# A pairwise-attention recommender tower on one core: pair columns in six 352-column chunks a step, the tile loop written out, scores of two steps at once

**Trace summary.** One profiled execution on the slowest core, in us unless ns is written; L12 is line 12 of the kernel. 1 busy time (PEld: TensorE's weight loads), 2 busy tenths in 40 slices (PEclk: granted clock), 3 DMA queues, 4 the chain that ended last, 5 costly groups with the idle time before them and its releaser, 6 DMA issues.

```text
span 1392.4 us, 28714 instructions
## 1 busy us (share of the span) xinstructions
PE 1284.9 (92%) x10797; PEld 1028.3 (74%) x10797; DVE 1144.0 (82%) x890; ACT 1147.0 (82%) x1420; POOL 420.8 (30%) x286
## 2 busy tenths in 40 slices
PE   1499999999899996999979999899998999999997
PEld 1377777887678774787757777687776887778876
DVE  3488899988899895897968979889787987999974
ACT  2499999799887995779967899779986799987981
POOL 7586068201850048100482005820076000000000
PEclk9999999999999998999989999999999999999999
DMA  3210041103120031100312004210132102111001
GB/s 102 89 32 25 2 110 49 44 2 97 34 58 17 1 105 43 41 16 1 105 43 56 1 1 109 53 42 2 56 67 52 31 2 75 20 31 47 1 1 31
DMA packets 50296, 59.04 MB, mean 42 GB/s; under 512 B 9192, under 2 KB 43632, under 8 KB 49136
## 3 DMA queue, kind: packets, MB, share of 16 engines
q1 hardware_dynamic: 41696, 39.80, 10.6%
q0 software_dynamic: 8448, 17.32, 4.8%
q10 hardware_dynamic: 16, 0.00, 0.0%
HBM read 36.12 MB, written 17.31 MB: 38 GB/s over the span
## 4 chain that ended last, share of the span: by engine, by line
PE 84%; ACT 7%; issue 3%; another core or an unknown queue 2%; POOL 2%; DVE 1%; DMA 1%; SPq 0%; ACTq 0%; POOLq 0%; DVEq 0%
PE ring L615 21%; PE scores L635 18%; PE ring L620 12%; PE ring L622 12%; PE ring L621 12%; ACT xt L392 4%; PE ring L663 4%; PE ring L679 2%; PE ring L643 2%; POOL x_rows L328 2%; ACT inner_hi L360 1%; ACT fm L351 1%; PE scores L650 1%; DVE inner L460 0%
## 5 line engine op out<-in xcount | busy, mean ns | idle before, releaser
L351 ACT ACTIVATE fm<-ring,attn_b_sb 128x528 f32<-128x528 f32 x1024 | 706.7, 703 | 169.0 <-PE ring L615 110.6
L460 DVE TENSOR_TENSOR inner<-xt 128x1584 f32 (+5 forms) x512 | 624.9, 1253 | 66.0 <-ACT xt L392 37.7
L480 DVE TENSOR_TENSOR inner_lo<-inner,inner_hi 128x1584 fp32r<-128x1584 f32 (+1 forms) x256 | 431.5, 1686 | 103.8 <-ACT inner_hi L360 81.6
L620 PE MATMUL ring<-inner_hi,attn_wt_lo 128*128 128x264 f32 x1424 | 465.0, 327 | 38.3 <-ACT fm L351 26.6
L328 POOL DMA_INDIRECT x_rows<-in_tbl,ids_now x264 | 405.2, 1535 | 79.4 <-issue 78.1
L621 PE MATMUL ring<-inner_lo,attn_wt_hi 128*128 128x264 f32 x1424 | 408.5, 287 | 0.0
L622 PE MATMUL ring<-inner_hi,attn_wt_hi 128*128 128x264 f32 x1424 | 408.2, 287 | 0.0
L615 PE MATMUL ring<-inner,attn_wt 128*128 128x264 f32 x1248 | 353.3, 414 | 22.3 <-issue 15.2
L360 ACT CAST inner_hi<-inner 128x1584 fp32r<-128x1584 f32 (+1 forms) x256 | 360.2, 1407 | 5.5 <-DVE inner L460 5.5
L615 PEld LDWEIGHTS ring<-inner,attn_wt 128*128 128x128 f32 x1248 | 219.5, 192 | 157.5 <-issue 79.9
L620 PEld LDWEIGHTS ring<-inner_hi,attn_wt_lo 128*128 128x128 f32 x1424 | 272.6, 191 | 59.4 <-ACT fm L351 30.9
(11 more groups left out here) (44 smaller groups left out, 269.8 us busy)
## 6 DMA issues: line engine op xcount, KB each, us to landing
x_dram<-x_rows SPq DMA_DIRECT2D x8, 2112.0 KB, 7.9
x_fields<-x_dram SPq DMA_DIRECT2D x128, 128.0 KB
x_rows<-in_tbl,ids_now POOLq DMA_INDIRECT x264
attn_t<-attn_turned SPq DMA_DIRECT2D x28, 128.0 KB
w_sb<-in_W_top SPq DMA_DIRECT2D x2, 512.0 KB
x_fields<-in_r_gnn_feature SPq DMA_DIRECT2D x1, 512.0 KB
h<-in_W_top SPq DMA_DIRECT2D x1, 256.0 KB
ids_all<-in_ids SPq DMA_DIRECT2D x1, 132.0 KB, 2.6
```

The lines of the kernel that those rows point to most:

```text
L351: nc.scalar.activation(dst, banks(("sample", s * GROUPS + j))[:, :, 0:HALF], ACT.Relu, bias=attn_b_sb[:, 0:1]).then_inc(s_fm, 1)
L460: return nc.vector.tensor_tensor(dst.rearrange("d (g k f) -> d g k f", g=n, k=K), lo, hi, ALU.mult)
L480: nc.vector.tensor_tensor(inner_lo[:, s % 2, 0:n], inner[:, s % 2, NATIVES[s] * PAIRS:], inner_hi[:, s % 2, 0:n].bitcast(FP32), ALU.subtra ...
L620: nc.tensor.matmul(dst, attn_wt_lo[:], hi, start=True, stop=False)
```

**Old kernel.**

- time, median of 3 (range): 1355.03 us (1354.59 to 1355.73)
- span of the profiled execution: 1392.4 us
- TensorE matmul busy: 1284.9 us (92%), 10797 instructions
- TensorE weight load busy: 1028.3 us (74%)
- VectorE busy: 1144.0 us (82%), 890 instructions
- ScalarE busy: 1147.0 us (82%), 1420 instructions
- GpSimd busy: 420.8 us (30%)
- chain of work that ended last: PE 84%, ACT 7%, issue 3%

**Reference program.**

```python
inner = x[:, row] * x[:, col]                      # 1024 x 528 x 128
fm = relu(einsum('bpd,ad->bpa', inner, attn_W) + attn_b)
scores = einsum('ba,bpa->bp', gnn_feature, fm)
attn = softmax(scores, axis=1)
attn_output = einsum('bp,bpd->bd', attn, inner) * 100.0
z = concatenate([gnn_feature, attn_output], axis=1)
h = concatenate([z, r_gnn_feature], axis=1)
h = maximum(h @ W_top1 + b_top1, 0.0)
h = maximum(h @ W_top2 + b_top2, 0.0)
y = h @ W_top3
```

**Patch.** The pair columns of a step (four samples, now consecutive ones) are treated as one row of 2112 columns and cut into six chunks of 352, two to a ring slot, so a step has three slots and three relus of 704 columns. One chunk is native in 21 steps of a tile and two in 11 (5 and 4 in the first two steps of all); the rest is split. VectorE makes one product of all four samples, three steps ahead, into three `inner` buffers; `inner_hi` and `fm` have three buffers, `inner_lo` two. ScalarE rounds behind the first relu of a step. TensorE reduces scores for two steps at once, after every second step. There is no hardware loop: all 256 steps are written out and wait on constants. The transposed attention and the row fields of the pooling are laid out anew in quarters, the gathers read the indices in place and start by groups of eight fields, and the last tile's pooling has buffers of its own; the matmuls that fill TensorE's idle time at the end are fewer and float32.

```diff
-    NATIVES = [2 if s in range(4, 17, 2) else 1 for s in range(STEPS)]
-    SPLIT = GROUPS - min(NATIVES)
+    CHUNK = 352
+    SLOTS = 3
+    CHUNKS = 2 * SLOTS
+    NATIVE_2 = (2, 4, 5, 8, 9, 11, 12, 14, 15, 17, 18)
+    NATIVE = [2 if S % STEPS in NATIVE_2 else 1 for S in range(ALL)]
+    NATIVE[0], NATIVE[1] = 5, 4
+    SPLIT = CHUNKS - 1
+    INNER_BUFS, HI_BUFS, LO_BUFS, FM_BUFS = 3, 3, 2, 3
...
-    FIELDS_AT = (7, 9, 11, 13)
-    XT_AT, MLP_AT = (16, 18, 20, 22, 24), (17, 19, 21)
+    FIELDS_AT = (7, 10, 13, 16)
+    XT_AT = (18, 20, 22, 24, 26)
+    MLP_AT = (19, 21, 23)
...
-        def tiles(eng, body):
-
-            body(Tile(0, 0), False, True)
-            with eng.Fori(0, T - 2) as loop:
-                body(Tile(loop, 1), True, True)
-            body(Tile(0, T - 1), True, False)
...
+            def relu(S, j):
+                act.wait_ge(s_hidden, SLOTS * S + j + 1)
+                if j == 0 and S >= FM_BUFS:
+                    act.wait_ge(s_red, (S - FM_BUFS) // 2 + 1)
+                dst = fm[:, S % FM_BUFS, 2 * j * CHUNK:2 * (j + 1) * CHUNK].rearrange("p (h n) -> p h n", h=2)
+                nc.scalar.activation(dst, slot(("hidden", S, j))[:, :, 0:CHUNK], ACT.Relu,
                                      bias=attn_b_sb[:, 0:1]).then_inc(s_fm, 1)
...
+            for S in range(ALL):
+                t, s = divmod(S, STEPS)
+                relu(S, 0)
+                if s == EXP_AT and t > 0:
+                    exps(t - 1)
+                if S + 2 < ALL:
+                    round_inner(S + 2)
+                if s == SCALE_AT and t > 0:
+                    scale_attn(t - 1)
+                relu(S, 1)
+                relu(S, 2)
...
+            def product(S):
+                if S >= INNER_BUFS:
+                    dve.wait_ge(s_lo, S - INNER_BUFS + 1)
+                    dve.wait_ge(s_hidden, natives_slot(S - INNER_BUFS))
...
+                dst = inner[:, S % INNER_BUFS].rearrange("d (g k f) -> d g k f", g=GROUPS, k=K)
+                nc.vector.tensor_tensor(dst, a, b, ALU.mult).then_inc(s_inner, 1)
...
+            def hidden(S):
+                native = NATIVE[S]
+                pe.wait_ge(s_inner, S + 1)
+                for j in range(SLOTS):
+                    unit = ("hidden", S, j)
+                    claim(unit)
                     for h in range(2):
+                        c = 2 * j + h
+                        dst = slot(unit)[:, h, 0:CHUNK]
+                        if c < native:
+                            last = nc.tensor.matmul(dst, attn_wt[:], inner[:, S % INNER_BUFS, c * CHUNK:(c + 1) * CHUNK],
                                                     start=True, stop=True)
                             continue
+                        if c == native:
+                            pe.wait_ge(s_lo, S + 1)
+                        at = (c - native) * CHUNK
+                        hi, lo = inner_hi[:, S % HI_BUFS, at:at + CHUNK], inner_lo[:, S % LO_BUFS, at:at + CHUNK]
                         nc.tensor.matmul(dst, attn_wt_lo[:], hi, start=True, stop=False)
                         nc.tensor.matmul(dst, attn_wt_hi[:], lo, start=False, stop=False)
                         last = nc.tensor.matmul(dst, attn_wt_hi[:], hi, start=False, stop=True)
                     last.then_inc(s_hidden, 1)
...
+            def reduce_steps(S0):
...
+                pe.wait_ge(s_fm, SLOTS * (S0 + 2))
+                for S in (S0, S0 + 1):
+                    s = S % STEPS
+                    for h in range(2):
+                        for j in range(GROUPS):
+                            at = j * PAIRS + h * HALF
+                            last = nc.tensor.matmul(scores[I * j:I * j + I, h, 0:HALF], block_of(s, j),
+                                                    fm[:, S % FM_BUFS, at:at + HALF], start=s == 0, stop=s == STEPS - 1,
+                                                    skip_group_check=True)
                 last.then_inc(s_red, 1)
...
+            for S in range(ALL):
+                hidden(S)
...
+                if S >= 2 and S % 2 == 0:
+                    reduce_steps(S - 2)
+            reduce_steps(ALL - 2)
             pe.wait_ge(s_exp, T)
-            keep_clock(48)
...
+            keep_clock(12)
+            for c in range(FJ):
+                fields(T - 1, c)
+                keep_clock(3)
```

More of the change, by code:

```diff
@@ L45 @@
 AX = mybir.AxisListType
[L48 to L71, removed]
 def afm_tower(nc, gnn, ids, tables, w1, b1, w2, b2, w3, attn_w, attn_b, out):
@@ L119, in afm_tower @@
-    REPEAT_STEPS = {XT_AT[c] + 1: c for c in range(K // FU)}
-    RING = 3
[L121 to L130, removed]
+    FJ = 4
@@ L132, in afm_tower @@
+    units = [("x_t", 0, c) for c in range(XJ)]
+    for S in range(ALL):
+        units += [("hidden", S, j) for j in range(SLOTS)] + jobs_of(S)
+    units += [("fields", T - 1, c) for c in range(FJ)] + [("mlp", T - 1, n) for n in range(3)]
+    place = {u: n for n, u in enumerate(units)}
     ctx = ExitStack()
@@ L252, in _, with fields_in, natives_slot, load_fields @@
+        def fields_in(c):
+            return min(FU, F - FU * c)
+        def natives_slot(S):
+            return SLOTS * S + -(-NATIVE[S] // 2)
+        block = ctx.enter_context(nc.Block())
         @block.sync
         def _(sp):
+            def load_fields(t, c, dst, signal):
+                for q in range(QS):
+                    first = t * P + QS * FN * c + q
+                    rows = x_dram[first:first + QS * (FN - 1) + 1:QS, 1:F, :]
+                    sp.dma_start(dst[q * I:(q + 1) * I], rows.rearrange("n f d -> f n d")).then_inc(signal, 16)
+            def spread_attn(c):
+                for q in range(QS):
+                    own = slice(q * I, (q + 1) * I)
+                    sp.dma_start(attn_t[own, c % 2, q], attn_turned[own, c * FN:(c + 1) * FN, :])\
+                        .then_inc(s_spread[c % 2], 16)
+            def store_rows(t):
+                for c in range(XJ):
+                    sp.wait_ge(s_gather[c], 16 * fields_in(c) * (t + 1))
+                sp.dma_start(x_dram[t * P:(t + 1) * P, :, :], x_rows[:]).then_inc(s_store, 16)
@@ L303, in _ @@
[L303 to L310, removed]
+            store_rows(0)
+            store_rows(1)
+            sp.wait_ge(s_setup_t, 2)
+            sp.wait_ge(s_store, 16)
+            load_fields(0, 0, x_fields[:, 0], s_fields[0])
@@ new lines, in _ @@
+            load_fields(0, 1, x_fields[:, 1], s_fields[1])
+            for t in range(T - 1):
+                sp.wait_ge(s_inv, 3 * (t + 1))
+                spread_attn(0)
+                spread_attn(1)
+                for c in (2, 3):
+                    sp.wait_ge(s_fields_done, FJ * t + c - 1)
+                    load_fields(t, c, x_fields[:, c % 2], s_fields[c % 2])
+                    spread_attn(c)
+                if t + 2 < T:
+                    store_rows(t + 2)
+                sp.wait_ge(s_store, 16 * (t + 2))
+                for c in (0, 1):
+                    sp.wait_ge(s_fields_done, FJ * t + c + 3)
+                    load_fields(t + 1, c, x_fields[:, c], s_fields[c])
@@ L407, in tile, with evacuate_xt @@
-            def tile(t, before, behind):
-                for s in range(STEPS):
-                    relus(t, s, 0)
-                    if before and s == 1:
-                        exps(t - 1)
-                    for j in range(1, GROUPS):
-                        relus(t, s, j)
-                    if s < STEPS - 2 or behind:
-                        round_inner(*step(t, s + 2))
-                    if behind and s in REPEAT_STEPS:
-                        repeat(t + 1, REPEAT_STEPS[s])
-                    if before and s == SCALE_STEP:
-                        scale_attn(t - 1)
-                    for job in jobs[s]:
-                        if job[0] == "x_t" and behind:
-                            evacuate(t + 1, job)
-                        if job[0] == "mlp" and before:
-                            evacuate(t - 1, job)
+            def evacuate_xt(t, c):
+                act.wait_ge(s_xt_done, XJ * t + c + 1)
+                if t > 1:
+                    act.wait_ge(s_weighted, FJ * (t - 1))
+                n = fields_in(c)
+                h = -(-n // 4)
+                src = slot(("x_t", t, c))[:, 0:h, 0:min(n, 4) * P].rearrange("p h (f b) -> p (h f) b", b=P)
+                dst = xt[:, t % 2, :, FU * c:FU * c + n].rearrange("d b f -> d f b")
+                nc.scalar.copy(dst, src).then_inc(s_xt_out, 1)
@@ new lines, in evacuate_mlp @@
+            def evacuate_mlp(t, n):
+                act.wait_ge(s_mlp_done, 3 * t + n + 1)
+                src = slot(("mlp", t, n))
+                if n < 2:
+                    m, b, h = ((M1, b1_sb, h1), (M2, b2_sb, h2))[n]
+                    for i in range(m - 1):
+                        nc.scalar.activation(h[:, i, :], src[:, 0, i * P:(i + 1) * P], ACT.Relu, bias=b[:, i:i + 1])
```

(157 more changed lines are left out.)

481 lines of the change are left out of this document (170 added, 311 removed).

**Estimate beforehand.** TensorE was taken to set the pace, ScalarE close behind. Savings of 32 (step), 5 (deeper buffers), 18 (loop ends) and 5 (fillers) sum to 60 us, so 1295 us; range 1255 to 1330, faster 0.89.

**Outcome.** Faster: a run takes 3.7% less time than it did.

| | before | after |
|---|---|---|
| time, median (range) | 1355.37 us (1354.59 to 1355.73) | 1305.33 us (1305.15 to 1305.67) |
| span of the profiled execution | 1392.4 us | 1303.1 us |
| ratio of times (95% interval) | | 0.9633 (0.9619 to 0.9647) |

The kernel is 50 us, or 3.7%, faster; 1295 us had been forecast, with a range of 1255 to 1330. The spans under the profiler differ by 89 us, which the times do not: only the kernel before grows by 37 us when it is profiled.

What follows compares the result with a forecast made beforehand.

Steps and rivals of the forecast that it cites:

- 32 for the step: Rewritten step: 4 us a tile taken from TensorE's and ScalarE's savings, 32 us in all.
- 5 for deeper buffers: Deeper buffers across the steps should recover perhaps 5 us more.
- 18 for the loop ends: Six loop ends, TensorE's halt and low clock after it, cost some 28 us under the profiler; 18 counted without it.
- 5 for fewer fillers at the end: Shorter fillers at the kernel's end give about 5 us.
- the main reason, that TensorE sets the pace and does less: TensorE sets the pace with ScalarE close behind; VectorE's busy time is level with ScalarE's, so gains on one engine are capped.
- The work on TensorE: Split matmuls fall from 534 to 447 a tile, weighted streamed columns from 223,000 to 218,000: 3 to 4 us a tile.
- A step with one native sample: TensorE's step before: scores 1.03 us, native part 0.80, 18 fp32r matmuls 0.12 apart, some 4.2 to 4.3 us.
- The paired scores: Pairing the scores on TensorE saves 16 changeovers of 0.1 to 0.2 us, 2 to 3 us a tile.
- ScalarE and the wide relus: Three relus of about 0.87 us replace four of 0.70, roundings grow from 1.41 to about 1.55: 3 to 4 us a tile.
- VectorE, forecast to break even: VectorE's work in the rewritten step about breaks even.
- The feared other side: Three wide slots, rounding between first two relus: TensorE waits 0.25 us more in each of 256 steps, end about 1360 us.
- Chunk width: On TensorE, 264 columns in 0.12 us are close to 0.11 of streaming, so wide chunks save only about 0.01 us a matmul.

**Why the prediction was right, and which of its terms were not.**

**The main cause.** The 50 us have two halves. Writing out the hardware loops alone, with no other edit, took the kernel from 1354.87 to 1329.59 us, 25 us. The rest, 24 us to 1305.33, came with the rewritten step, where TensorE is the limit (a tile is 128 samples, a step four): in a middle tile its matmuls fell from 154.9 to 149.8 us, while its idle time rose from 1.6 to 3.9 us. That leaves 2.8 us a tile, about 22 us for eight; the seven tiles between the first and the last maximum of the scores lost 20.6 us, and the start 2.2. The first half is shown by a run of its own. For the second the trace shows where the time went, but no run isolates which edit brought it.

**Direction and total.** Forecast were 60 us less, by four terms: 32 for the step, 5 for deeper buffers, 18 for the loop ends and 5 for fewer fillers at the end. Measured were 50. The direction held, and so did the main reason, that TensorE sets the pace and does less. The sum came out near because its errors partly offset each other: the loop ends were worth 7 us more than counted, the step with its buffers and the end 18 us less (24 against 42).

**The work on TensorE.** A step with one native sample was put at 4.2 to 4.3 us. The three terms named for it (1.03, 0.80 and 18 times 0.12) give only 4.0; the rest are the changeovers, and such a step of the kernel with written-out loops took 4.30 us from one start of the scores to the next. 5 to 7 us a tile were worked out and 4 counted. TensorE's own work fell by 5.1: native and split matmuls together from 106.3 to 103.4 us (3 to 4 expected), scores from 32.9 to 30.7 (2 to 3 expected). A 352-column split matmul starts 0.16 us after the one before it and a 264-column one 0.12, both 0.45 ns a column, so width itself saves next to nothing. More of the 2.9 us comes from the smaller native share. Its columns fell from 39 samples' worth, 20592 a tile, to 43 chunks of 352, 15136, which chunks of a sixth of a step allow where samples are a quarter of it. A second native sample in a step of the kernel with written-out loops adds 0.89 us and the six fp32r matmuls in its place would add 0.72, so 0.32 ns a column; as an estimate the 5456 columns that changed sides are worth 1.8 us a tile. What was missed is that 2.3 of the 5.1 us came back as idle time, so that the net gain was 2.8 a tile, not 4.

**The paired scores.** The changed kernel reduces the scores of two steps at once. This is the step of the forecast that failed outright: 2 to 3 us a tile were credited to fewer changeovers. The changeovers did get fewer, but with the scores reduced one step at a time the changed kernel took 1301.56 us, 4 us less than with pairs. Its TensorE spent 2.4 us a tile more on scores and 2.8 us less idle. With pairs TensorE's waits for relus come to 25.3 us over the kernel at the two main lines (17.3 and 8.0), against 4.8 with single scores. Two things go with pairs that could cause these waits: the scores stand in one piece of 1.91 us in which no ring slot is filled, and a buffer of relu results comes free only after every second step. The run took both away at once and does not tell them apart. The forecast priced the work and not the wait that it moves.

**The loop ends.** They were priced at 18 us from TensorE's own halt of 2.8 us and the 4.5 us at a granted clock of 0.62 behind it, for six loop ends, marked down for the profiler. The trace has five such halts, 15.2 us together, so the measured 25 us are 5 a halt. What was not in the sum: ScalarE and VectorE have loop ends of their own (5.23 and 6.19 us idle in one of them), and TensorE began to wait again for the relus 7 to 9 us behind its own halt at four of the five, up to 4.5 us at a time. The clock was under-counted too: it fell again 10 to 14 us behind the first fall at three of the loop ends, with a mean of 0.83 over 30 us at each, where the forecast took one fall at each. Marking down the profiled cost was right: under the profiler the loops cost 66 us (spans of 1392.4 and 1326.0), nearly three times as much. Without the profiler the looped kernel has a mean granted clock of 0.991 and the one with written-out loops 0.999 to 1.000. A mean that is 0.9% lower over 1355 us takes at most 12 us of TensorE's work, so by this estimate up to half of the 25 us is the clock and the rest standing still. The fall of the clock to 0.62 is near half speed, that is the lower of TensorE's two levels, 1.2 GHz, for most of that stretch, and it came right after TensorE had stood still for 2.80 us; another halt, of 3.00 us, had no fall behind it, and the clock stayed at 1.00 over the 20 us around it. With the loops written out a middle stretch of 20 us has a clock of 1.00. The Trainium skill, in Advanced Engine Details and Errata under Control Flow Timing, gives about 51 ns for a branch and 108 ns for a compare and branch. By that, as an estimate, six rounds of the loop would cost below 1 us; the trace has a 2.80 us halt of TensorE at one of them, and the measurement decides. What each engine does in its halt is not shown by any run, nor is how much of the gain comes from waiting on constants instead of values worked out from the loop's register, which the same edit brought.

**ScalarE and the wide relus.** A relu of 704 columns was estimated at 0.87 us and measures 0.867; the mean rounding was estimated at 1.55 and measures 1.567. The relief was forecast at 3 to 4 us a tile, which does not come out of these numbers: 0.19 us less for the relus and 0.14 more for the rounding in each of 32 steps are 1.6. Measured against the kernel with written-out loops it is 9.9 us (from 142.65 to 132.76 busy in a middle tile). The durations of single instructions mislead here, because relus that follow each other overlap in the profile; three in a row in the kernel before took 1.88 us and not 2.11:

```profile
376.53 1.88 ACT L351 ACTIVATE fm<-ring,attn_b_sb 128x528 f32<-128x528 f32 x3
```

Little of this can have shortened the kernel, as TensorE had only 1.6 us of idle time a tile to lose before the step was rewritten. VectorE, forecast to break even, went from 141.1 to 144.1 us in the same tile. The fixed part is visible here: 528 columns take 703 ns and 704 take 867, 0.93 ns a column and some 210 ns for the instruction, worked out from these two. The Trainium skill, in VectorE: DVE Perf Modes under the TRN2 errata, says that ScalarE's and VectorE's operations on SBUF sources pay a fixed extra per instruction. The roundings read SBUF and agree as far as they go: 1063 ns for 1056 columns and 1504 for 1584 leave some 180 ns beside 0.84 a column. How much of the 180 is the extra no run here shows.

**The feared other side.** It was said that with three wide slots and a rounding between the first two relus TensorE would wait for ScalarE 0.25 us more a step, up to 1360 us. For three slots the opposite holds: with the rounding moved behind the last relu the kernel took 1323.98 us, 19 us more. VectorE then waited 98.1 us for roundings instead of 17.9, and TensorE for VectorE's subtraction 16.2 us, in seven waits of 2.3. About 7 of the 19 us are the clock: in five of seven tiles its mean was 0.99, and these tiles took 157.4 to 157.8 us against 156.1. For four slots of 264 columns in the same ring of three the fear is true and larger than stated: 1443.29 us with the early rounding and 1374.34 with the late one.

**Chunk width.** No run isolates it, since four slots and three slots want the rounding in different places. With the rounding behind the last relu in both, 352 columns beat 264 by 50 us (1323.98 against 1374.34). Of these, 12 us lie before the first maximum of the scores, where the narrow kernel also lacks the extra native columns of the first two steps. Of the 6.4 us a tile between them 4.9 are TensorE's native and split matmuls (107.5 and 102.6 us), and 1.7 its idle time. Against the kernel before with its loops written out, the same matmuls fell by only 2.9 us. That the slots come out even with the ring of three is a possible reason for the calmer waits; it was not tried with a ring of another size.

**The small terms.** Deeper buffers were given 5 us. Only the lead of the product was tried: two steps ahead instead of three the kernel took 1308.34 us, so it is worth 3. The buffers did not lower TensorE's idle time as a whole. The shorter fillers (matmuls that fill TensorE's idle time at the end) were given 5 us. The stretch behind the last maximum of the scores takes 32.2 us with the old end and written-out loops, and 32.1 with the new one, which has other changes too; so the end as a whole brought nothing.

**What to carry to other kernels.**

Price a change on the engine that is the limit twice: what its own instructions lose, and which waits the new grouping moves onto it. Batching two steps of work saved 2.4 us of changeovers a tile here and cost 2.8 us of waits. The place of one instruction of 1.5 us in another engine's queue was worth 19 us with three slots a step and minus 69 with four, so it has to be looked at again whenever the slots change. Here a hardware loop cost TensorE, ScalarE and VectorE a halt each where it jumps back, which shows in the neighbours' idle time and in the granted clock, and not only in the halt of the engine that sets the pace.

**What was not expected of the hardware.**

Loop ends cost far more under the profiler than without it: the kernel with loops had a profiled span 37 us above its time (1392.4 against 1355.37), while the four written-out kernels of this table have a span 2 to 4 us below theirs.

| kernel | time | profiled span |
|---|---|---|
| before, loops | 1355.37 us | 1392.4 us |
| before, loops written out | 1329.59 us | 1326.0 us |
| changed | 1305.33 us | 1303.1 us |
| changed, single scores | 1301.56 us | 1298.2 us |
| changed, product two ahead | 1308.34 us | 1305.5 us |

So the trace of a looped kernel shows where its loop ends halt, but not how long they do without the profiler.
